# Five low splits and the first expert's moved from VectorE to GpSimd in a fused attention and mixture-of-experts kernel

## The diff under test

The low splits of the two first experts' chunks all go to GpSimd, and so does the down chunk (2) of ranks 2, 3 and 4: behind the scatter-adds of slots 2, 5 and 8. One rank here is one expert, in the order of use. The waits for them count both engines' semaphores. In the tail of attention VectorE's first norm of the last block's first half moves from in front of unit 14 to behind the units, its statistics move with it, and the second norm moves into slot 1; the two table steps that give `used` move to slot 7. Loads, high splits and low splits of the later experts are dealt to other slots.

```diff
-    LOADS = {0: ((2, 0), (2, 1)), 1: ((2, 2), (3, 0)), 2: ((3, 1),), 3: ((3, 2),), 4: ((4, 0),), 5: ((4, 1),), 6: ((4, 2),),
-             9: ((5, 0), (5, 1)), 10: ((5, 2),), 12: ((6, 0), (6, 1)), 13: ((6, 2),), 15: ((7, 0), (7, 1)), 16: ((7, 2),)}
+    LOADS = {0: ((2, 0), (2, 1)), 1: ((2, 2),), 2: ((3, 0),), 3: ((3, 1),), 4: ((3, 2),), 5: ((4, 0),), 6: ((4, 1),), 7: ((4, 2),),
+             10: ((5, 0),), 11: ((5, 1),), 12: ((5, 2),), 13: ((6, 0),), 14: ((6, 1),), 15: ((6, 2),), 16: ((7, 0),), 17: ((7, 1),), 18: ((7, 2),)}
...
-    LOWS = {1: ((1, 2),), 2: ((2, 0),), 3: ((2, 1), (2, 2), (3, 0)), 5: ((3, 1),), 6: ((3, 2), (4, 0)), 7: ((4, 1),), 9: ((4, 2),),
-            11: ((5, 0),), 12: ((5, 1),), 13: ((5, 2),), 14: ((6, 0),), 15: ((6, 1),), 16: ((6, 2),), 17: ((7, 0),), 18: ((7, 1),), 19: ((7, 2),)}
+    LOWS = {2: ((2, 0),), 3: ((2, 1),), 4: ((3, 0),), 5: ((3, 1),), 6: ((4, 0),), 7: ((4, 1),),
+            12: ((5, 0),), 13: ((5, 1),), 14: ((5, 2),), 15: ((6, 0),), 16: ((6, 1),), 17: ((6, 2),), 18: ((7, 0),), 19: ((7, 1),), 20: ((7, 2),)}
+    POOL_LOWS = {2: ((2, 2),), 5: ((3, 2),), 9: ((4, 2),)}
+    ON_POOL = ((0, 0), (0, 1), (0, 2), (1, 0), (1, 1), (1, 2), (2, 2), (3, 2), (4, 2))
...
-        def low_parts(rank, n):
-            return 3 * rank + n - (2 if rank > 0 else 0)
+        def low_parts(eng, rank, n):
+            parts = [(r, m) for r in range(E) for m in range(3) if (r, m) < (rank, n)]
+            by_pool = sum(1 for part in parts if part in ON_POOL)
+            at_least(eng, s["w_lo_pool"], by_pool)
+            at_least(eng, s["w_lo"], len(parts) - by_pool)
...
                 second_norm(NI - 1, 1)
+                for n in range(3):
+                    split_low_pool(pool, 0, n)
...
-                route_rstd(NI, 1, 0)
                 pool.wait_ge(s["gated"], 2)
                 send_rows(NI - 1, 1)
-                split_low_pool(pool, 1, 0)
-                split_low_pool(pool, 1, 1)
+                for n in range(3):
+                    split_low_pool(pool, 1, n)
+                route_rstd(NI, 1, 0)
...
                 for j in range(1, COUNT_SLOT):
                     slot(*divmod(j, RT))
+                    for part in POOL_LOWS.get(j, ()):
+                        split_low_pool(pool, *part)
...
                 scatter_add(*divmod(COUNT_SLOT + 2, RT))
+                for part in POOL_LOWS[COUNT_SLOT + 3]:
+                    split_low_pool(pool, *part)
                 scatter_add(*divmod(COUNT_SLOT + 3, RT))
...
                     if static and j - 1 in FIRST_USE:
-                        pe.wait_ge(s["w_lo"], low_parts(FIRST_USE[j - 1], 3))
+                        low_parts(pe, FIRST_USE[j - 1], 3)
...
                     if last and u == 15:
                         rows_T(0, 0)
-                        norm_stats(NI, 0)
                         first_table()
...
                     then(fill_slots(0, NA)).then_inc(s["table_a"], 1)
+                def tiles_used():
                     then(v.tensor_scalar(used[:, :], start_a[:, :], -1.0, float(NA), ALU.mult, ALU.add))
                     then(v.scalar_tensor_tensor(used[:, :], used[:, :], 0.0, full[:, :], ALU.max, ALU.min))
...
                     if static and j == 1:
+                        second_norm(0)
                         first_norm(1)
                         norm_stats(NI, 1)
...
                     if static and j == COUNT_SLOT + 1:
+                        tiles_used()
                         count_tiles()
...
                     if u == 14:
                         rank_experts()
-                        first_norm(0)
                     slot(NI - 1, u)
                     if u == 6:
                         find_lead()
-                    if u in (10, 12):
-                        split_low(dve, 0, (u - 10) // 2)
...
                 transposed_out(NI, 2)
+                first_norm(0)
+                norm_stats(NI, 0)
                 gated(0, 0)
                 rows_T(0, 1)
-                split_low(dve, 0, 2)
-                second_norm(0)
```

More of the change, by code:

```diff
@@ L94, in gated_xattn_moe @@
     FIRST_USE = {2: 1, 5: 2, 7: 3, 9: 4, 15: 5, 18: 6, 21: 7}
-    LOADS = {0: ((2, 0), (2, 1)), 1: ((2, 2), (3, 0)), 2: ((3, 1),), 3: ((3, 2),), 4: ((4, 0),), 5: ((4, 1),), 6: ((4, 2),),
-             9: ((5, 0), (5, 1)), 10: ((5, 2),), 12: ((6, 0), (6, 1)), 13: ((6, 2),), 15: ((7, 0), (7, 1)), 16: ((7, 2),)}
-    HIGHS = {1: ((1, 2), (2, 0)), 2: ((2, 1), (2, 2)), 3: ((3, 0),), 4: ((3, 1),), 5: ((3, 2),), 6: ((4, 0),), 7: ((4, 1),), 8: ((4, 2),),
-             11: ((5, 0),), 12: ((5, 1),), 13: ((5, 2),), 14: ((6, 0),), 15: ((6, 1),), 16: ((6, 2),), 17: ((7, 0),), 18: ((7, 1),), 19: ((7, 2),)}
-    LOWS = {1: ((1, 2),), 2: ((2, 0),), 3: ((2, 1), (2, 2), (3, 0)), 5: ((3, 1),), 6: ((3, 2), (4, 0)), 7: ((4, 1),), 9: ((4, 2),),
-            11: ((5, 0),), 12: ((5, 1),), 13: ((5, 2),), 14: ((6, 0),), 15: ((6, 1),), 16: ((6, 2),), 17: ((7, 0),), 18: ((7, 1),), 19: ((7, 2),)}
+    LOADS = {0: ((2, 0), (2, 1)), 1: ((2, 2),), 2: ((3, 0),), 3: ((3, 1),), 4: ((3, 2),), 5: ((4, 0),), 6: ((4, 1),), 7: ((4, 2),),
+             10: ((5, 0),), 11: ((5, 1),), 12: ((5, 2),), 13: ((6, 0),), 14: ((6, 1),), 15: ((6, 2),), 16: ((7, 0),), 17: ((7, 1),), 18: ((7, 2),)}
+    HIGHS = {1: ((2, 0),), 2: ((2, 1), (2, 2)), 3: ((3, 0),), 4: ((3, 1),), 5: ((3, 2),), 6: ((4, 0),), 7: ((4, 1),), 8: ((4, 2),),
+             12: ((5, 0),), 13: ((5, 1),), 14: ((5, 2),), 15: ((6, 0),), 16: ((6, 1),), 17: ((6, 2),), 18: ((7, 0),), 19: ((7, 1),), 20: ((7, 2),)}
+    LOWS = {2: ((2, 0),), 3: ((2, 1),), 4: ((3, 0),), 5: ((3, 1),), 6: ((4, 0),), 7: ((4, 1),),
+            12: ((5, 0),), 13: ((5, 1),), 14: ((5, 2),), 15: ((6, 0),), 16: ((6, 1),), 17: ((6, 2),), 18: ((7, 0),), 19: ((7, 1),), 20: ((7, 2),)}
+    POOL_LOWS = {2: ((2, 2),), 5: ((3, 2),), 9: ((4, 2),)}
+    ON_POOL = ((0, 0), (0, 1), (0, 2), (1, 0), (1, 1), (1, 2), (2, 2), (3, 2), (4, 2))
     with ExitStack() as ctx:
@@ L945, in expert_slot @@
                     if static and j in FIRST_USE:
-                        pe.wait_ge(s["w_lo"], low_parts(FIRST_USE[j], 2))
-                        pe.wait_ge(s["w_lo_pool"], 2)
+                        low_parts(pe, FIRST_USE[j], 2)
                     if static and j == 2:
@@ L968, in expert_slot @@
                     if static and j == 1:
-                        pe.wait_ge(s["w_lo"], 3)
+                        low_parts(pe, 0, 3)
                     if static and j - 1 in FIRST_USE:
-                        pe.wait_ge(s["w_lo"], low_parts(FIRST_USE[j - 1], 3))
+                        low_parts(pe, FIRST_USE[j - 1], 3)
                     if static and j == 2:
@@ L983, in _ @@
                 transpose_out(NI, 0)
-                pe.wait_ge(s["w_lo"], 2)
+                low_parts(pe, 0, 2)
                 pe.wait_ge(s["exp"][0], UPI * NI)
@@ L1157, in _ @@
                 rows_T(0, 1)
+                split_high(act, 1, 2)
                 for j in range(1, UNROLLED):
```

## The computation

```python
def reference(...):
    x = x + tanh(g_xattn[0]) * xattn(layernorm(x), ctx_768, Wq, Wk, Wv, Wo, bo)   # 16 heads of 64
    x = x + tanh(g_ffn[0]) * ffn(layernorm(x), ln_gamma, ln_beta, router_w, gate_up_w, down_w)
    return x

def ffn(x, ...):
    xn = layernorm(x) * gamma + beta
    probs = softmax(clip(xn @ router_w.T)); topk_p, topk_i = top_k(probs, 2)
    for e in range(8):                       # 2048 tokens, 256 features, 512 hidden
        gate, up = split((xn * dense_gate[:, e:e+1]) @ gate_up_w[e].T)
        out += (silu(gate) * up) @ down_w[e].T
    return x + out
```

## Baseline

| what | value |
|---|---|
| median of three runs | 580.41 us |
| the profiled execution | 582.76 us, span 580.7 us |
| TensorE busy | 523.3 us (90%) |
| VectorE busy | 342.4 us (59%) |
| ScalarE busy | 288.6 us (50%) |
| GpSimd busy | 229.6 us (40%) |
| TensorE busy, 425 to 440 us | 8.91 us of 15, granted clock 0.77 |
| TensorE busy, 440 to 455 us | 14.95 us of 15, granted clock 1.00 |
| TensorE busy, 530 to 560 us | 30.00 us of 30, granted clock 1.00 |

### Profiler output for the unedited kernel

How to read it: one execution, slowest core, us unless ns; L and a number is a source line. 1 busy time by engine, 2 the same in 40 slices (tenths; PEclk the granted TensorE clock), 3 DMA queues, 4 the chain that set the end, 5 groups by cost and what they waited for, 6 DMA issues and landing times.

```text
span 580.7 us, 12118 instructions
## 1 busy us (share of the span) xinstructions
PE 523.3 (90%) x3712; PEld 476.1 (82%) x3713; DVE 342.4 (59%) x813; ACT 288.6 (50%) x877; POOL 229.6 (40%) x313
## 2 busy tenths in 40 slices
PE   8899999999999898999988789996859999999991
PEld 6789999998999898998978677875748777888881
DVE  7756666667677577675686777767425542333330
ACT  4346566655555456465455636573325533434330
POOL 5260000329006783037560374436234343333443
PEclk9999999999999999999899789999979999999996
DMA  8600000000100201001050165544645423333322
GB/s 244 198 2 1 1 1 1 20 1 2 37 2 1 73 0 36 0 0 65 10 163 2 49 206 157 147 108 129 189 116 139 102 40 54 54 55 54 54 38 27
DMA packets 28414, 37.46 MB, mean 64 GB/s; under 512 B 3216, under 2 KB 24464, under 8 KB 28368
## 3 DMA queue, kind: packets, MB, share of 16 engines
q1 hardware_dynamic: 21216, 27.54, 15.5%
q0 software_dynamic: 7152, 9.33, 9.9%
HBM read 24.12 MB, written 12.73 MB: 63 GB/s over the span
## 4 chain that ended last, share of the span: by engine, by line
PE 30%; DMA 19%; issue 18%; DVE 14%; ACT 8%; POOL 4%; POOLq 3%; DVEq 3%; another core or an unknown queue 1%; SPq 0%; ACTq 0%
DMA out_dram<-yq,to_row 18%; PE bank L759 6%; PE bank L737 6%; PE bank L683 5%; ACT probs L1031 4%; PE bank L699 4%; PE bank L713 3%; DVE nmax L1216 3%; POOLq L580 2%; PE bank L862 2%; DVEq L1226 2%; POOL tok L570 2%; DVE o_sb L1227 2%; PE bank L746 1%; POOL expert_queue L527 1%
## 5 line engine op out<-in xcount | busy, mean ns | idle before, releaser
L1031 ACT ACTIVATE probs<-bank,nmax 128x154 f32<-128x154 f32 x256 | 97.6, 388 | 124.5 <-DVE nmax L1216 121.4
L737 PEld LDWEIGHTS bank<-vdiag,pT 128*128 128x128 f32 (+1 forms) x640 | 79.9, 196 | 9.9 <-DVE oT_lo L1240 9.8
L737 PE MATMUL bank<-vdiag,pT 128*128 128x128 f32 (+2 forms) x640 | 81.8, 276 | 6.6 <-DVE oT_lo L1240 6.6
L581 POOL DMA_INDIRECT out_dram<-yq,to_row x39 | 61.6, 1579 | 35.0 <-issue 17.8
L916 PE MATMUL bank<-gu_hi,xqT_hi 128*128 (+1 forms) x156 | 69.0, 442 | 0.0
L1216 DVE TENSOR_REDUCE nmax<-bank 128x2 f32<-128x308 f32 x128 | 59.9, 469 | 7.7 <-PE bank L699 6.7
L916 PE MATMUL bank<-gu_hi,xqT_lo 128*128 (+1 forms) x156 | 62.4, 400 | 0.0
L916 PE MATMUL bank<-gu_lo,xqT_hi 128*128 (+1 forms) x156 | 62.2, 398 | 0.0
L1556 DVE TENSOR_TENSOR hid<-hid,bank 128x512 f32<-128x512 f32 x39 | 26.8, 687 | 59.5 <-PE bank L916 54.8
L713 PE MATMUL bank<-ident,probs 128*128 128x128 f32 (+1 forms) x320 | 47.1, 278 | 6.8 <-ACT xfT L1044 2.8
L1031 ACT ACTIVATION_READ_ACCUMULATOR probs<-bank,nmax 128x1 f32 x256 | 51.0, 199 | 0.0
(11 more groups left out here) (206 smaller groups left out, 1437.8 us busy)
## 6 DMA issues: line engine op xcount, KB each, us to landing
gu_raw<-in_gate_up_wT_dram SPq DMA_DIRECT2D x16, 512.0 KB
xq<-expert_queue SPq DMA_DIRECT2D x39, 128.5 KB, 2.5
dn_raw<-in_down_wT_dram SPq DMA_DIRECT2D x8, 512.0 KB
x<-in_x_dram SPq DMA_DIRECT2D x4, 512.0 KB, 12.9
out_dram<-out SPq DMA_DIRECT2D x8, 256.0 KB
expert_queue<-zrow SPq DMA_DIRECT2D x9, 128.5 KB, 2.3
wq_raw<-in_L_xattn_Wq_dram SPq DMA_DIRECT2D x1, 1024.0 KB, 11.5
wo_raw<-in_L_xattn_Wo_dram SPq DMA_DIRECT2D x1, 1024.0 KB, 10.2
```

The lines of the kernel that those rows point to most:

```text
L581: nc.gpsimd.indirect_dma_start(out[:, :], bass.IndirectOffsetOnAxis(to_row[:, 0:1], 0), yq[p][:, :], None, compute_op=ALU.add).then_inc(s[ ...
L737: last = nc.tensor.matmul(at[:, col0 + j0 * DH:col0 + j0 * DH + n], pT[u % 2][0:rows, b, :], v, start=(b == 0), stop=(b == NBLK - 1), skip ...
L1031: last = nc.scalar.activation(probs[u % 4][:, j * NKB:(j + 1) * NKB], S_BANK[hf][:, m * NKB:(m + 1) * NKB], ACT.Exp, bias=nmax[:, u % 4, j ...
```

## A guess before measuring

VectorE before two TensorE waits, then GpSimd's scatter-adds from about 357 to 430 us, set the time. Front gain cancels against slot 5's split; the late chunk's 4 to 5 us, half returned, adds about 3 us: 583.5 us, range 576 to 590.

## Measured

Change in run time: +1.6%.

The changed kernel takes 589.52 us (median of 10 runs, 585.64 to 594.3) beside 581.4 us for the kernel before (10 runs): the ratio is 1.016, with a 95% interval from 1.0113 to 1.0207, so it is 8 to 9 us slower. Ratios are of the fast executions of each kernel, so they can differ a little from the ratio of two medians. The profiled execution took 591.16 us, its span 589.0 us. Counted exactly, seven low splits went from VectorE to GpSimd: three of the first expert and the down chunks of ranks 1 to 4, so four and not five (as the title has it) beside the first expert's.

The account below looks back on a forecast made before the run.

Parts of the forecast that it names:

- the direction: Whole kernel: about 3 us longer; chances 0.13 faster by over 1%, 0.58 within 1%, 0.29 slower by over 1%.
- the stall: Slot 10: TensorE stalls some 14 us for rank 4's chunk, ready near 424.5; slot 13's product 4 to 5 us late.
- half would be given back: After slot 13: half of its 4 to 5 us lateness returns, since small waits for rows behind it vanish.
- the front: Tail of attention: VectorE loses a 1.22 us split and some 2 us of norm work; expert stage 2 to 3 us earlier.
- The split in front of the row sends: GpSimd behind slot 5's scatter-add: the split costs its 2.4 us there, which eats the gain of the front.
- The forecast's other side: Split behind slot 5 hides, whole front gain reaches GpSimd, stall ends at 422: 577 us; 0.13 for faster by over 1%.
- three slots of 4.9 us: From rank 4's chunk being ready at 424.5 to slot 13's product near 439: three slots of 4.9 us.
- The split behind the scatter-add of slot 2: GpSimd behind slot 2's scatter-add: the split fits almost wholly into the DMA's flight.
- The cost of a split on GpSimd: Each low split made by GpSimd takes 4.71 / 2 = 2.4 us.

## Looking back

### Why the prediction had the direction right and the size wrong

**The main cause.** The changed kernel is 1.6% slower (589.52 us beside 581.4 us) mainly because GpSimd makes the low split of the fourth-ranked expert's down chunk only behind the scatter-add of slot 8, after TensorE wanted it in slot 10: a wait of 10.2 us. With that chunk alone back on VectorE the kernel took 581.18 us beside 579.12 us for the kernel before, ratio 1.0027 (0.9992 to 1.0061), so 7.7 of about 9 us went. With the split left on GpSimd but placed two scatter-adds earlier the ratio was 1.0019 (0.9979 to 1.006). So the place is the cause, not the work.

**The forecast and the stall.** It said that TensorE would stall some 14 us in slot 10, that slot 13 would be 4 to 5 us late where the kernel before waits for rows anyway, and that half would be given back: 3 us in all, 583.5 us. The mechanism was right and the size was not. In the full change slot 13 was 12.5 us late, 7.7 us more than forecast: the chunk was ready 4.2 us later than forecast, and from there to the product of slot 13 it took 3.5 us longer.

In the kernel before with that one chunk moved, slot 13 was 4.4 us late and the kernel 0.36% (2 us) slower. That looks like the forecast, but is luck: the chunk was ready 3.3 us earlier than forecast, and slot 13 followed 2.9 us later than forecast.

**The step that failed: the front.** The forecast let the tail of attention become 2 to 3 us shorter, since VectorE loses a split of 1.22 us and a norm, its statistics and two table steps (2 us) there. It then set that against the 2.4 us that a split in front of GpSimd's row sends costs, so that the scatter-adds came no later than before. In fact the front became longer: the first slot's product came 6.0 us later than before. Three small VectorE operations lasted 1.10, 2.36 and 2.24 us and not 0.2 us, because GpSimd was making the first expert's splits (2.36 us each) at that moment. So 5.1 us were added where two splits of 1.22 us were taken away.

With these three splits back on VectorE the stretched operations were gone, the first slot's product came 3.9 us earlier and the kernel took 584.51 us beside 579.12 us, ratio 1.010 (1.006 to 1.0139). In the kernel before, moving those three splits alone made the first slot's product 2.9 us later. What makes up the rest of the 6.0 us no run shows.

The moved norm gave nothing back. With all splits on their old engines and only the moves and the new dealing, the first slot's product was at 328.5 us beside 328.1 us before, and the ratio was 0.9977 (0.9942 to 1.0011), which includes no change. The norm had left its old place, but it and its statistics stand in VectorE's order right in front of the first slot's product. In the changed kernel VectorE had no idle time between them:

```profile
351.13 0.82 DVE L1286 TENSOR_SCALAR xin<-x,mv_b,rstd_b 128x256 f32<-128x256 f32 x2
352.04 0.75 DVE L1276 BATCH_NORM_STATS2 stat_b<-xin 128x6 f32<-128x256 f32 x2
352.87 0.25 DVE L1279 BATCH_NORM_AGGREGATE mv_b<-stat_b 128x2 f32<-128x6 f32 x2
353.04 0.66 DVE L1569 TENSOR_TENSOR hid<-hid,bank 128x512 f32<-128x512 f32 x1
```

The warning could be read in the profile of the kernel before. Its chain of waits has a VectorE operation on 8 elements a partition that takes 1.10 us:

```profile
292.76 1.10 DVE lead_of L1471
```

and the GpSimd timeline of the same execution has an addition that ends with it (292.56 + 1.27 = 293.83, beside 292.76 + 1.10 = 293.86):

```profile
292.56 1.27 POOL L496 TENSOR_TENSOR xf<-xf,beta_b 128x512 f32<-128x512 f32 x1
```

The Trainium skill ("SBUF — State Buffer", section "Who interferes with whom") says that VectorE and GpSimd share a pair of memory ports which one instruction holds to its end, and that a VectorE operation with two inputs in SBUF waits for a GpSimd instruction that reads SBUF. For `tensor_scalar`, which has one such input, it says that it can wait too, in a mode that uses both ports; a `tensor_reduce` never does on this chip. The traces agree: two of the three stretched operations are of the first kind and the one of 2.36 us is of the second, and the reduction at 313.37 us, beside the same GpSimd split, kept its 0.19 us.

**How the delays add.** Late starts cost nothing while TensorE waits for queue rows later anyway: with only the first expert's splits moved, the first slot was 2.9 us late and the kernel level with before (ratio 1.0011), because its waits for rows fell from 10.8 to 6.4 us. With the wait for the chunk in slot 10 that cushion is gone. The next table has three kernels with that wait, counted from ScalarE's first copy of transposed tokens in each profile:

| kernel | scatter-add of slot 0 | of slot 4 | of slot 8 | chunk ready | slot 13 | last slot |
|---|---|---|---|---|---|---|
| before, this chunk on GpSimd | 341.0 | 364.3 | 400.6 | 404.6 | 422.2 | 547.5 |
| changed, first expert's splits on VectorE | 342.7 | 366.9 | 403.6 | 407.5 | 425.5 | 549.9 |
| changed | 346.5 | 372.1 | 408.2 | 412.1 | 430.4 | 554.8 |

A delay of GpSimd at the scatter-add of slot 8 reaches the last slot nearly whole. Of the 7.6 us between the first row and the last, 5.5 us stood at the first scatter-add, and 2.3 us more came by that of slot 4, which waited 4.19 us for ScalarE's copy of the down product; why the expert stage lost these is open.

**The split in front of the row sends was sized too high.** It was to cost 2.4 us. From the scatter-add of slot 5 to the first row send it took 5.6 us before and 6.1 us in the changed kernel, so the split cost about 0.5 us; GpSimd had stood idle for 3.5 us there before:

```profile
386.21 1.69 POOL L581 DMA_INDIRECT out_dram<-yq,to_row  x1 [0.85 <-POOL to_row L579]
...
391.78 1.67 POOL L527 DMA_INDIRECT expert_queue<-rows,row_at  x1 [3.51 <-issue]
```

The same stretch in the changed kernel:

```profile
396.17 2.50 POOL L588 DMA_INDIRECT out_dram<-yq,to_row  x1 [0.86 <-POOL to_row L586]
398.14 2.95 POOL L208 TENSOR_TENSOR dn_lo<-dn_raw,dn_hi 128x1024 fp32r<-128x1024 f32 x1
...
402.26 1.94 POOL L532 DMA_INDIRECT expert_queue<-rows,row_at  x1 [0.88 <-issue]
```

It was 5.1 to 5.6 us in the four kernels without that split and 6.0 to 6.4 us in the four with it. The forecast's other side, that this split hides too, was thus nearly right, but there was no gain of the front to pass on.

**A second size that was too small.** From the split to the product of slot 13 the forecast took three slots of 4.9 us, 14.7 us. It was 18.2 us: TensorE began the down product at 431.94 us, and the product of slot 11 followed only 7.6 us later, the next two 5.2 and 4.5 us. The stretch behind the wait ran at a lower clock; the windows of the changed kernel (busy us of TensorE, weight loads, VectorE, ScalarE and GpSimd, then granted clock, DMA share, GB/s) show it:

```profile
410.00:425.00 15.00, 8.73 (x48) 6.63 (x46) 6.67 (x17) 4.86 (x9) 7.18 (x9) 1.00 0.45 106
425.00:440.00 15.00, 8.06 (x37) 7.32 (x38) 1.15 (x2) 2.03 (x4) 6.08 (x6) 0.66 0.54 136
440.00:455.00 15.00, 15.00 (x91) 12.61 (x90) 7.36 (x12) 7.67 (x14) 5.91 (x8) 1.00 0.54 139
...
432.00:434.00 2.00, 2.00 (x9) 2.00 (x10) 0.00 (x0) 0.00 (x0) 0.00 (x0) 0.50 0.15 51
434.00:436.00 2.00, 2.00 (x11) 1.90 (x10) 0.00 (x0) 0.72 (x2) 0.19 (x1) 0.50 0.00 0
436.00:438.00 2.00, 2.00 (x9) 1.60 (x8) 0.69 (x1) 0.47 (x2) 1.50 (x2) 0.71 0.00 0
438.00:440.00 2.00, 2.00 (x14) 1.74 (x13) 0.46 (x1) 0.83 (x2) 0.27 (x2) 1.00 0.67 82
```

After TensorE had stood idle for 10 us it worked its first 4 to 5 us at 0.50, the lower of the two levels (1.2 GHz and not 2.4). The twelve down products of this slot took 2.7 us (from 431.94), those of the next slot 1.4 us (from 439.27). By an estimate from these rows, 5 us at half the clock make up some 2.5 of the 3.5 us. The kernel before had a mean of 0.77 around its own wait of 6.7 us.

**What was right.** The direction, and the place of the stall. The split behind the scatter-add of slot 2 hid as forecast: the adds of slots 2 and 3 were issued 5.3 us apart before and 5.1 us after. The cost of a split on GpSimd, forecast as 2.4 us, was 2.36 us alone and 2.9 us in the expert stage. That some of the delay would come back was right, but not the share: of 12.5 us in slot 13 the last slot kept 8.0, so about a third came back and not half.

### What to carry to other kernels

When work is handed to a less busy engine, ask at which point in that engine's program order it will be reached, and compare that time with the moment at which its reader wants it: the same split two scatter-adds earlier cost nothing that could be measured. A delay ahead of an existing wait is free only as long as that wait stays the last to end, so two parts that cost 0.1% and 0.4% alone can belong to a change that costs 1.6%. Work that is moved ahead of or behind a wait gives nothing if it still stands in front of the next thing that its engine has to deliver, as the norm did here. Before moving elementwise work to GpSimd, look in the timeline for small VectorE operations that last as long as a GpSimd operation beside them.

### What the runs showed of the hardware

VectorE operations of 0.2 us on SBUF data lasted up to 2.36 us while GpSimd made a subtraction of 128x1024 elements, and ended within 0.05 us of it. With the splits back on VectorE the same operations took 0.18 to 0.19 us, and this came back with lengths of 1.10, 2.36 and 2.25 us in the kernel before with only those splits moved. It works the other way too: in the kernel before, GpSimd's add on one element a partition took 1.04 us (378.97 to 380.01 us) beside a VectorE split from 378.75 to 379.97 us, where it takes 0.19 us elsewhere.

TensorE's granted clock was 0.50 in the first 4 us behind the idle stretch of 10 us, and 1.00 again from 438 us. A subtraction of 128x1024 elements took GpSimd 2.36 us in the tail of attention and 2.9 us in the expert stage, and VectorE 1.22 us.
